# ScalarE spreads the scales of a weight batch, VectorE multiplies by the sign, and a third set of batch buffers

### What does this kernel compute?

```python
def ternary_quant(w_fp32, g=64):
    w = w_fp32.astype(jnp.bfloat16)
    w_g = w.reshape(-1, g)
    scale = jnp.clip(jnp.mean(jnp.abs(w_g), axis=-1, keepdims=True), 1e-08, None)
    q = jnp.clip(jnp.round(w_g / scale), -1, 1)
    w_hat = (q * scale).reshape(w.shape)
    return w + jax.lax.stop_gradient(w_hat - w)

h = _layernorm(x) * (1 + ca) + sa
x = x + ga * attn(h)                      # projection, gates, recurrence, projection
h = _layernorm(x) * (1 + cb) + sb
gate, up = jnp.split(h @ ternary_quant(w_gate_up).T, 2, axis=-1)
hn = rms_norm(_silu(gate) * up)
x = x + gb * (hn @ ternary_quant(w_proj).T)
```

### What was edited?

The scales of a batch, one for each group of 64, are spread to full width by a ScalarE copy (`spread`), one slot after the cast and behind the next batch's cast. VectorE compares with the spread scales and multiplies the sign with them; both stand in `quantise` now, and GpSimd's part is gone. A third set of the three batch buffers is there, and two buffers for spread scales. VectorE sums a batch ahead of quantising the one before. Batches 12 and 13 are cast in slots 15 and 19 rather than 18 and 22. In slots 12 to 15 of the first iteration TensorE turns a batch behind the attention's matmuls rather than ahead of them.

```diff
-        q_w = [batch(h2b, 0), batch(h2b, 1)]
-        q_m = [batch(as_bf16(hid), 0), batch(as_bf16(hid), 1)]
-        q_s = [batch(as_bf16(hb), 0), sb("q_s1", [P, 3 * 512], bf16)[:, :]]
+        q_more = sb("q_more", [P, 6, 3 * 512], bf16)
+        q_w = [batch(h2b, 0), batch(h2b, 1), q_more[:, 0, :]]
+        q_m = [batch(as_bf16(hid), 0), batch(as_bf16(hid), 1), q_more[:, 1, :]]
+        q_s = [batch(as_bf16(hb), 0), q_more[:, 2, :], q_more[:, 3, :]]
+        q_b = [q_more[:, 4, :], q_more[:, 5, :]]
+        NB = 3
-        PREP_SLOT = (0, 1, 2, 3, 5, 6, 8, 9, 11, 12, 13, 14, 18, 22, 26, 28)
+        PREP_SLOT = (0, 1, 2, 3, 5, 6, 8, 9, 11, 12, 13, 14, 15, 19, 26, 28)
 # TensorE
-                    if h is not None and not a2:
+                    late = a2 or hm >= 12
+                    if h is not None and not late:
                         prep(h)
...
                         gates(1)
+                    if h is not None and late and not a2:
+                        prep(h)
 # ScalarE, prep
-                if h >= 2:
-                    act.wait_ge(sg["tern_turned"], 3 * (h - 1))
+                if h >= NB:
+                    act.wait_ge(sg["tern_turned"], 3 * (h - NB + 1))
+            def spread(h):
+                act.wait_ge(sg["scale_made"], h + 1)
+                if h >= 2:
+                    act.wait_ge(sg["q_signed"], 2 * h - 3)
+                    act.wait_ge(sg["q_masked"], h - 1)
+                A(q_b[h % 2].rearrange("p (n g) -> p n g", g=GROUP),
+                  q_sc[:, h, :].unsqueeze(2).to_broadcast([P, NQ, GROUP]), ACT.Copy).then_inc(sg["scale_spread"], 1)
...
                         prep(h)
+                    h = prep_of(i, hm, SCALE)
+                    if h is not None:
+                        spread(h)
 # VectorE, prep and quantise
-                V.tensor_tensor(grp(q_m[p]), grp(q_m[p]), q_sc[:, h, :].unsqueeze(2).to_broadcast([P, NQ, GROUP]),
-                                ALU.is_gt).then_inc(sg["q_step"], 1)
             def quantise(h):
+                dve.wait_ge(sg["scale_spread"], h + 1)
+                dve.wait_ge(sg["raw_sign"], h + 1)
+                V.tensor_tensor(q_m[p], q_m[p], q_b[h % 2], ALU.is_gt).then_inc(sg["q_masked"], 1)
+                V.tensor_tensor(q_s[p], q_s[p], q_b[h % 2], ALU.mult).then_inc(sg["q_signed"], 1)
...
                 V.tensor_tensor(q_s[p], q_s[p], q_m[p], ALU.mult)
                 V.tensor_tensor(q_m[p], q_s[p], q_w[p], ALU.subtract)
+                    h = prep_of(i, hm, SCALE)
+                    if h is not None:
+                        prep(h)
                     h = prep_of(i, hm, QUANTISE)
                     if h is not None:
                         quantise(h)
-                    h = prep_of(i, hm, SCALE)
-                    if h is not None:
-                        prep(h)
 # GpSimd, prep
-                G.tensor_tensor(sign, sign, q_sc[:, h, :].unsqueeze(2).to_broadcast([P, NQ, GROUP]), ALU.mult)\
-                 .then_inc(sg["signed_made"], 1)
```

More of the change, by code:

```diff
@@ L119, in adaln_block @@
         h2b = h2[:, :, :, :].rearrange("p a k t -> p (a k t)").bitcast(bf16)
-        q_w = [batch(h2b, 0), batch(h2b, 1)]
-        q_m = [batch(as_bf16(hid), 0), batch(as_bf16(hid), 1)]
-        q_s = [batch(as_bf16(hb), 0), sb("q_s1", [P, 3 * 512], bf16)[:, :]]
+        q_more = sb("q_more", [P, 6, 3 * 512], bf16)
[4 more added lines that the diff above has]
+        NB = 3
         NQ = 3 * NGRP
-        q_sum = sb("q_sum", [P, 2, NQ], f32)
+        q_sum = sb("q_sum", [P, NB, NQ], f32)
         q_sc = sb("q_sc", [P, HM, NQ], bf16)
@@ L156, in adaln_block @@
             "exp_made", "sp_step", "sp_made", "brow_done", "brow_kept", "row_made", "raw_cast", "raw_sign", "raw_abs",
-            "q_step", "scale_made", "signed_made", "tern_made", "tern_turned", "tern_kept", "row_step",
+            "q_summed", "scale_spread", "q_masked", "q_signed", "scale_made", "signed_made", "tern_made", "tern_turned", "tern_kept", "row_step",
             "z1_ready", "t1_done", "t1_free", "h1_hi", "h1_lo", "win_done", "win_free", "xs_hi", "xs_lo",
@@ L371, in prep @@
                     for k in range(KD):
-                        for n, src in enumerate((q_w[h % 2], q_m[h % 2])):
+                        for n, src in enumerate((q_w[h % NB], q_m[h % NB])):
                             last = mm(Y[t % NT][:, k * P:(k + 1) * P], src[:, part * 512 + k * P:part * 512 + (k + 1) * P],
@@ L582, in prep @@
             def prep(h):
-                if h >= 2:
-                    act.wait_ge(sg["tern_turned"], 3 * (h - 1))
+                if h >= NB:
+                    act.wait_ge(sg["tern_turned"], 3 * (h - NB + 1))
                 for t in range(3 * h, 3 * h + 3):
                     act.wait_ge(sg[f"raw_in{t % 4}"], 16 * (t // 4 + 1))
-                    A(q_w[h % 2][:, t % 3 * 512:(t % 3 + 1) * 512], raw[:, t % 4, :], ACT.Copy).then_inc(sg["raw_cast"], 1)
+                    A(q_w[h % NB][:, t % 3 * 512:(t % 3 + 1) * 512], raw[:, t % 4, :], ACT.Copy).then_inc(sg["raw_cast"], 1)
                 act.wait_ge(sg["raw_cast"], 3 * h + 3)
-                A(q_m[h % 2], q_w[h % 2], ACT.Abs, scale=2.0).then_inc(sg["raw_abs"], 1)
-                A(q_s[h % 2], q_w[h % 2], ACT.Sign).then_inc(sg["raw_sign"], 1)
+                A(q_m[h % NB], q_w[h % NB], ACT.Abs, scale=2.0).then_inc(sg["raw_abs"], 1)
+                A(q_s[h % NB], q_w[h % NB], ACT.Sign).then_inc(sg["raw_sign"], 1)
+            def spread(h):
[5 more added lines that the diff above has]
+                  q_sc[:, h, :].unsqueeze(2).to_broadcast([P, NQ, GROUP]), ACT.Copy).then_inc(sg["scale_spread"], 1)
             def keep(h):
@@ L896, in prep @@
             def prep(h):
-                p = h % 2
+                p = h % NB
                 grp = lambda v: v.rearrange("p (n g) -> p n g", g=GROUP)
                 dve.wait_ge(sg["raw_abs"], h + 1)
-                V.tensor_reduce(q_sum[:, p, :], grp(q_m[p]), AX.X, ALU.add).then_inc(sg["q_step"], 1)
-                dve.wait_ge(sg["q_step"], 3 * h + 1)
+                V.tensor_reduce(q_sum[:, p, :], grp(q_m[p]), AX.X, ALU.add).then_inc(sg["q_summed"], 1)
+                dve.wait_ge(sg["q_summed"], h + 1)
                 V.tensor_scalar(q_sc[:, h, :], q_sum[:, p, :], 0.5 / GROUP, 1e-8, ALU.mult, ALU.max)\
                  .then_inc(sg["scale_made"], 1)
-                dve.wait_ge(sg["scale_made"], h + 1)
-                V.tensor_tensor(grp(q_m[p]), grp(q_m[p]), q_sc[:, h, :].unsqueeze(2).to_broadcast([P, NQ, GROUP]),
-                                ALU.is_gt).then_inc(sg["q_step"], 1)
             def quantise(h):
[L913 to L917, removed]
+                p = h % NB
+                dve.wait_ge(sg["scale_spread"], h + 1)
+                dve.wait_ge(sg["raw_sign"], h + 1)
+                V.tensor_tensor(q_m[p], q_m[p], q_b[h % 2], ALU.is_gt).then_inc(sg["q_masked"], 1)
+                V.tensor_tensor(q_s[p], q_s[p], q_b[h % 2], ALU.mult).then_inc(sg["q_signed"], 1)
+                dve.wait_ge(sg["q_masked"], h + 1)
+                dve.wait_ge(sg["q_signed"], 2 * h + 1)
+                V.tensor_tensor(q_s[p], q_s[p], q_m[p], ALU.mult).then_inc(sg["q_signed"], 1)
+                dve.wait_ge(sg["q_signed"], 2 * h + 2)
                 V.tensor_tensor(q_m[p], q_s[p], q_w[p], ALU.subtract).then_inc(sg["tern_made"], 1)
```

### What did one profiled run look like?

The page is one execution under the profiler, slowest core; times in us unless marked ns, Lnnn a source line. Parts: engine busy times, 40 slices in busy tenths (PEclk is TensorE's granted clock), DMA queues, the critical chain, the costliest instruction groups (busy, mean ns, idle before and its releaser), DMA issues.

```text
span 2042.8 us, 27068 instructions
## 1 busy us (share of the span) xinstructions
PE 1893.8 (93%) x9078; PEld 910.9 (45%) x9078; DVE 1573.8 (77%) x2467; ACT 1116.5 (55%) x1754; POOL 428.6 (21%) x439
## 2 busy tenths in 40 slices
PE   6551689999999999999999999999999999999998
PEld 4531334444444444444444444444444444444444
DVE  6859888796969697887969696978879696969632
ACT  5565474637455564747374655646373745556332
POOL 3322302121112222121212122221212111222211
PEclk9665789999999999999999999999999999999999
DMA  6421022332323232423323232323233232323232
GB/s 209 159 67 31 31 63 63 76 73 78 72 82 72 72 82 55 99 62 84 70 72 72 83 71 72 82 59 95 62 74 70 82 72 82 72 72 63 62 73 52
DMA packets 74232, 155.31 MB, mean 76 GB/s; under 512 B 8785, under 2 KB 16977, under 8 KB 74194
## 3 DMA queue, kind: packets, MB, share of 16 engines
q0 software_dynamic: 26448, 82.32, 21.1%
q1 hardware_dynamic: 47746, 72.51, 10.3%
HBM read 54.67 MB, written 33.55 MB: 43 GB/s over the span
## 4 chain that ended last, share of the span: by engine, by line
PE 80%; ACT 5%; DVE 3%; issue 2%; POOL 0%; ACTq 0%; DVEq 0%; POOLq 0%
PE Y L478 21%; PE PG L468 20%; PE PU L468 20%; PE PX L331 9%; PE PX L408 8%; ACT ev L613 3%; ACT ra L655 1%; PE PX L382 1%; PE PX L495 1%; ACT rb L657 1%; DVE rfg L1110 0%; ACT sqr L731 0%; DVE q_sum L901 0%; DVE lnt L993 0%; ACT hr L728 0%
## 5 line engine op out<-in xcount | busy, mean ns | idle before, releaser
L468 PE MATMUL PG<-h,wgu 128*128 128x512 f16 x2048 | 491.4, 380 | 0.4 <-ACT hid L721 0.4
L468 PE MATMUL PU<-h,wgu 128*128 128x512 f16 x2048 | 485.5, 380 | 3.0 <-DVE wgu L974 2.6
L478 PE MATMUL Y<-wpr,hr 128*128 128x512 bf16 x2048 | 487.7, 381 | 0.0
L728 ACT ACTIVATE hr<-hb 128x512 f16<-128x512 f32 x256 | 160.5, 627 | 360.8 <-DVE hb L1164 360.4
L721 ACT ACTIVATE hid<-PG 128x512 f32<-128x512 f32 x256 | 151.7, 593 | 361.7 <-PE PG L468 361.5
L468 PEld LDWEIGHTS PG<-h,wgu 128*128 128x128 bf16 x2048 | 197.0, 98 | 250.4 <-DVE h L1023 23.6
L468 PEld LDWEIGHTS PU<-h,wgu 128*128 128x128 bf16 x2048 | 200.6, 98 | 239.6 <-DVE wgu L974 3.1
L478 PEld LDWEIGHTS Y<-wpr,hr 128*128 128x128 f16 x2048 | 200.2, 99 | 238.6 <-DVE ev L1187 7.4
L1164 DVE TENSOR_TENSOR hb<-PU,hid 128x512 f32<-128x512 f32 x256 | 175.6, 686 | 144.3 <-PE PU L468 141.7
L1323 POOL TENSOR_TENSOR tick<-tick 128x1 f32<-128x1 f32 x127 | 66.2, 521 | 906.5 <-ACT sqr L731 802.0
L1169 DVE TENSOR_TENSOR hr<-hb,hr 128x512 f16<-128x512 f32 x256 | 175.1, 684 | 47.1 <-ACT hr L728 47.1
(11 more groups left out here) (190 smaller groups left out, 2437.7 us busy)
## 6 DMA issues: line engine op xcount, KB each, us to landing
hid<-sqr POOLq DMA_DIRECT2D x127, 512.0 KB, 4.5
z<-in_L_attn_x_dram SPq DMA_DIRECT2D x32, 512.0 KB, 4.0
x1n<-in_L_attn_x_dram SPq DMA_DIRECT2D x32, 512.0 KB, 4.0
out_dram<-x1n SPq DMA_DIRECT2D x32, 512.0 KB, 2.8
sqr<-in_L_ffn_w_gate_up_dram SPq DMA_DIRECT2D x32, 256.0 KB, 3.7
out_dram<-yb POOLq DMA_DIRECT2D x15, 512.0 KB, 5.7
out_dram<-ev POOLq DMA_DIRECT2D x15, 512.0 KB, 7.4
sqr<-in_L_ffn_w_proj_dram SPq DMA_DIRECT2D x16, 256.0 KB, 3.4
```

Of the source, the lines that this page charges most:

```text
L468: last = mm(bank[:, :], wgu[:, k, up * H + hm * P:up * H + (hm + 1) * P], h2[:, p, k, :], start=k == p == 0, stop=k == KD - 1 and p == 1)
L478: last = mm(Y[j][:, :], hr[:, hm % 4, p, j * P:(j + 1) * P], wpr[:, hm, :], start=hm == p == 0, stop=hm == HM - 1 and p == 1)
L728: A(hr[:, hm % 4, 0, :], hb[:, hm % 2, :], ACT.Copy).then_inc(sg["hid_hi"], 1)
```

### What were the times without the change?

| | |
|---|---|
| median of 3 runs | 2040.01 us (2039.6 to 2041.24) |
| profiled execution: time, span | 2044.53 us, 2042.8 us |
| busy TensorE, VectorE, ScalarE, GpSimd | 1893.8, 1573.8, 1116.5, 428.6 us |
| of 150 to 200 us: busy TensorE, VectorE, ScalarE | 9.05, 45.30, 29.31 us |
| of 300 to 350 us: busy TensorE, VectorE, ScalarE | 50.00, 43.29, 17.14 us |
| first matmul of the feed-forward's up half, start of the steady work | 276.71 us |
| GpSimd's product with the sign, one batch | 4.26 us, 16 times |

### Faster or slower?

The kernel needs nearly the same time, 0.19% less.

The changed kernel takes 2038.51 us (median of 20 runs, 2031.36 to 2039.5), the kernel before 2041.62 us in the same series; the ratio is 0.9981, with a 95% interval of 0.9974 to 0.9987. So the change saves 3 to 4 us of 2040 (3.1 between the medians, 3.9 by the ratio), and the predicted 12 us are not there: the time lies above the range's upper end of 2037 us.

A forecast was written before the change was run, and what follows sets the result against it. Only the set-up, about the first 276 us, could move, bound by batch hand-offs between engines and later VectorE's attention work. Savings of 16 us less 2.4 and 2 gave about 12 us: 2028 us, range 2015 to 2037.

The forecast's parts named there:

- VectorE does 0.15 us more for each batch, 2.4 us over sixteen: Set-up, VectorE: comparison falls from 1.758 to about 0.953 us, another product of 0.953 us comes in; 2.4 us added.
- The tail of the first iteration gives about 8 us: First iteration's tail: turns put behind input projection and gates remove about 8 us of TensorE's 5.79 and 4.03 us stalls.
- The spreads cost ScalarE 23 us where it is idle, but for 2 us late in the set-up: ScalarE in the set-up: spreads of 1.467 us each, in idle time except about 2 us ahead of the input projection's evictions.
- The first 100 us give about 5 us: Start of the set-up: about 5 us saved from removed waits, which partly overlap and partly end in waits for weight loads.
- ScalarE's wait of 17.6 us for a turned batch mostly goes with a third set: Set-up, ScalarE: the 17.6 us wait for a turned batch before casting the next should mostly go with a third set.
- The second iteration gives 3 us, less 2 us for late evictions: Set-up's second iteration: 3 us of waits saved; about 2 us added late in the set-up by spreads ahead of evictions.
- The strongest rival: ScalarE's spreads wait behind VectorE's attention work, delaying evictions 1.5 us in ten batches: about 2055 us; slower by over 0.2%: 0.07.

### Why was the prediction wrong?

**The main cause of what was measured.** The whole gain comes from two parts that work only together: TensorE turns a batch behind the attention's matmuls, and a third set of buffers lets ScalarE go on casting meanwhile. Added to the kernel before with GpSimd's product left in place, the two (with the new slots) brought 2037.25 us beside 2041.74 us, a ratio of 0.9975 (0.9966 to 0.9984). The later turns alone took 2042.7 us and the third set with its slots alone 2041.95 us, beside 2041.58 us. The new slots were never tried apart from the third set, but the stage in which the time is gained (43.7 to 34.6 us, table below) ends before batch 12, the first that they move, is cast. And the full change took 2038.51 us, and 2037.59 us in a second series: spreading the scales on ScalarE and giving GpSimd's product to VectorE (below, the move), the bulk of the diff, brought nothing that can be measured.

**Where the move's gain went.** The set-up by stages, read from the timelines of one execution each (us). The later part of the program takes 1760 to 1763 us in all of them.

| | before | changed | changed, second trace | third set, later turns, GpSimd's product |
|---|---|---|---|---|
| profiled time | 2044.53 | 2032.64 | 2039.71 | 2037.44 |
| start to first transposes | 108.6 | 108.1 | 112.0 | 108.9 |
| to the last gate evicted | 43.7 | 38.5 | 40.3 | 34.6 |
| to the first output projection | 64.5 | 62.1 | 62.1 | 67.3 |
| to VectorE's first product of the hidden layer | 63.6 | 61.8 | 62.2 | 65.1 |
| sum | 280.3 | 270.4 | 276.5 | 276.0 |

With the move the second iteration's two stages are 5.2 and about 3 us shorter (67.3 to 62.1, 65.1 to 61.8 or 62.2). The move gives back 3.9 to 5.7 us in the tail of the first iteration (34.6 to 38.5 or 40.3). Of the second trace's 5.7 us, 1.7 us are TensorE's own: a batch's turn took 2.57 us instead of 1.51 us and the projection behind it 5.98 instead of 5.34 us, at a mean granted clock of 0.79 of full speed, so in part at the lower of its two levels, instead of 1.00; ahead of it TensorE had stood idle for 2.25 us, in the first trace for 1.87 us. Some is given back in the first stretch as well: the transposes began at 105.6 to 108.9 us in the four traces with GpSimd's product and at 108.1 to 112.0 us in the three with the spread in the change's order. Single traces differ by up to 4 us there, so that last part is a tendency and no more.

What the move costs stands ahead of TensorE's turn. This is VectorE's timeline in one slot of that tail, with GpSimd's product kept and then in the changed kernel:

```profile
119.50 0.95 DVE L920 TENSOR_TENSOR q_more<-q_more 128x1536 bf16<-128x1536 bf16 x1
120.49 0.96 DVE L922 TENSOR_TENSOR q_more<-q_more 128x1536 bf16<-128x1536 bf16 x1
121.37 1.74 DVE L905 TENSOR_REDUCE q_sum<-hid 128x24 f32<-128x1536 bf16 x1
```

```profile
119.54 1.75 DVE L917 TENSOR_REDUCE q_sum<-hid 128x24 f32<-128x1536 bf16 x1
...
121.41 0.95 DVE L927 TENSOR_TENSOR q_more<-q_more 128x1536 bf16<-128x1536 bf16 x1
122.27 0.95 DVE L928 TENSOR_TENSOR q_more<-q_more 128x1536 bf16<-128x1536 bf16 x1
123.33 0.96 DVE L931 TENSOR_TENSOR q_more<-q_more 128x1536 bf16<-128x1536 bf16 x1
124.32 0.96 DVE L933 TENSOR_TENSOR q_more<-q_more 128x1536 bf16<-128x1536 bf16 x1
```

With the product kept, VectorE makes two passes (1.95 us), hands the batch to TensorE, and only then sums and compares the next one. In the changed kernel the next batch's sum and four passes stand ahead of the hand-over, 5.74 us, although the whole slot's work is nearly the same (5.62 us with the product kept). TensorE then waits 1.87 and 6.15 us for the batch between the halves of the projection and of the gates, nothing and 2.35 us with the product kept. With the turns ahead of the attention's matmuls the same difference shows: TensorE waited 9.07 and 7.83 us with the move and 5.79 and 4.03 us with the third set and GpSimd's product. And the first batch of all was turned at 31.8 to 33.3 us in the three traces with the move in the change's order, at 25.6 to 27.1 us in the four without it.

**The prediction point by point.**

- *VectorE does 0.15 us more for each batch, 2.4 us over sixteen.* This step failed. The price of its passes was right, 0.954 and 0.951 us for the two that replace one of 1.758 us. But TensorE waits for what stands ahead of the turn, and that grew by 3.8 us (1.95 to 5.74 us): the two passes, and the next batch's sum, whose new place the prediction put at nothing. A term the other way was missing too: GpSimd's products had stretched VectorE's other instructions (next but one section), and even with that gain the move came out even.
- *The tail of the first iteration gives about 8 us, since TensorE no longer stalls 5.79 and 4.03 us for a batch.* Right for the turns and the third set: that stage fell from 43.7 to 34.6 us with GpSimd's product kept. In the full change it fell only to 38.5 and 40.3 us, as the stalls came back behind the first halves, 1.87 and 6.15 us.
- *The spreads cost ScalarE 23 us where it is idle, but for 2 us late in the set-up.* The price was right, 16 times 1.470 us. The place was not: three spreads stand in that tail, where ScalarE is idle for only 3.9 of 38.5 us. The first delays the evictions of the transposes, which begin 4.4 us after the transposes instead of 3.1 us. The other two also add 1.47 us each ahead of evictions, but beside VectorE's longer work; what they cost by themselves no run shows.
- *The first 100 us give about 5 us, from waits for GpSimd and for a turned batch.* This step failed too: the transposes started 0.5 us earlier in one trace and 3.4 us later in the other. Both kinds of wait went, but the first turn came 5.0 us later (26.75 to 31.78 us): 1.2 us from a spread ahead of an exponential that VectorE waits for, and 3.8 us from the sum and the two passes. And a batch's quantising, behind the next batch's sum, now waits for that batch's cast (14.7 us of such waits, 5.1 us before). With spread and quantising put ahead of the next batch's cast and sum, the transposes came at 104.4 us. That is no remedy: the kernel then took 2049.52 us, as ScalarE stood 14.4 us for VectorE's sums in the tail.
- *ScalarE's wait of 17.6 us for a turned batch mostly goes with a third set.* The wait went, to nothing, but with the third set and its slots alone that bought nothing (2041.95 us): the casts came earlier, and the batch was still not quantised when TensorE reached it. It pays only once the turns stand later.
- *The second iteration gives 3 us, less 2 us for late evictions.* It gave 2.4 us up to the output projection and 1.4 to 1.8 us behind it, about 4 us in all, a little more than forecast.

In the second trace, which lies 1.2 us above the median of the twenty runs, the set-up is 3.8 us shorter than in the trace of the kernel before, itself 2.9 us above its median: 3.4 us lost in the first stretch, 3.4 us gained in the tail and 3.8 us in the second iteration. The faster first trace owes most of its lead to a first stretch 3.9 us shorter, which is luck of that execution.

The strongest rival, ScalarE held up behind VectorE in program order, did not happen in the change's order: a spread waited 2.5 us in all for its scales. It happened with the orders swapped.

### What carries over to other kernels?

Price a moved pass by what stands ahead of the hand-over that another engine waits for, in the timeline of each stage, not by the sum of busy time: here VectorE's work for a slot hardly changed, and its part ahead of the turn nearly tripled. A buffer set and an order of issue can be two halves of one change: the later turns alone moved TensorE's stall behind ScalarE's casts, the third set alone left it where it was, and only both together saved time. When an execution's length varies by several us, two single traces show the mechanism and not the size.

### What did the runs show of the hardware?

GpSimd's product held up VectorE in a way that no wait shows. In the kernel before, a product ran from 198.68 us for 4.26 us; here are GpSimd's timeline, VectorE's timeline beside it, and the scan's durations over the whole execution (min/median/max, ns):

```profile
198.68 4.26 POOL L1309 TENSOR_TENSOR q_s<-q_s,q_sc 128x1536 bf16<-128x1536 bf16 x1 [17.11 <-DVE q_sc L903]
```

```profile
198.57 1.76 DVE L908 TENSOR_TENSOR hid<-hid,q_sc 128x1536 bf16<-128x1536 bf16 x1
200.25 5.17 DVE L1110 TENSOR_TENSOR_SCAN rfg<-rc,carry,ra 128x256 f32<-128x256 f32 x4
```

```profile
L1110 DVE TENSOR_TENSOR_SCAN rfg<-rc,carry,ra x64: 719/726/3240, 200.2 to 1890.4; 128x256 f32<-128x256 f32 x64
```

The same line in the changed kernel:

```profile
L1125 DVE TENSOR_TENSOR_SCAN rfg<-rc,carry,ra x64: 723/727/750, 196.5 to 1879.0; 128x256 f32<-128x256 f32 x64
```

The first of the four scans took 3.24 us instead of 0.73 us: it counts as busy, yet it ends 203.49 - 202.94 = 0.55 us after GpSimd's product, about as if it had begun only then. Two more instructions beside products show the same: the split of the input weights took 4.84 us before and 2.28 us after, that of the first half of the output weights 3.77 and 1.22 us. Together the three stretched by 2.51 + 2.56 + 2.55 = 7.6 us, and four more groups, each with an instruction beside a product, took 7.0 us more than in the changed kernel. The comparison on VectorE (1.76 us), which also has two inputs in SBUF and each time begins just ahead of the product (198.57 and 198.68 us above), took the same time at all sixteen; whether the product's 4.26 us hold a wait for it, no run shows.

The Trainium skill's page "SBUF — State Buffer", section "Who interferes with whom", states that VectorE and GpSimd share a pair of ports under an exclusive lock, and that a VectorE instruction with two SBUF inputs contends with a GpSimd instruction that reads SBUF. The trace agrees: the 3.24 us scan, with two SBUF inputs, ends 0.55 us behind the product.
